# Rounding of the second activation quantization in the feed-forward stage: VectorE or ScalarE

### Which function is being tuned?

```python
def act_quant(x):
    scale = 127.0 / jnp.clip(jnp.max(jnp.abs(x), axis=-1, keepdims=True), 1e-05)
    return jnp.clip(jnp.round(x * scale), -128, 127) / scale
...
h = bit_linear(x, w1)                 # act_quant(x) @ quantized w1, 1024 -> 4096
h = depthwise_conv1d(h.transpose(0, 2, 1), conv_w, conv_b)
h = jax.nn.silu(h.transpose(0, 2, 1))
return bit_linear(h, w2)              # act_quant(h) @ quantized w2, 4096 -> 1024
```

### Which lines change?

The rounding leaves VectorE. ScalarE adds the constant in place in `ct1` (Identity activation with a bias), drains, and subtracts it in a second activation that writes `hqg`. The multiply stays on VectorE. Since `ct1` holds two chunks and is now read by ScalarE, the multiplies of each pair wait until ScalarE has finished the pair before. The `w2` matmuls wait on ScalarE's counter, and the SiLU of the next block, which overwrites `Hb2`, waits for the multiply that read it.

```diff
@@ emit_w2_sub
-                r.wait(r.tensor, ve, ve_hq[2 * glob + 1])
+                r.wait(r.tensor, sc, ve_hq[2 * glob + 1])
@@ emit_conv_silu
-                r.wait(r.scalar, ve, ve_hq[hc])
+                r.wait(r.scalar, ve, ve_hqm[hc])
@@ emit_hq_batch
                 r.wait(r.vector, sc, sc_sil[c0 + 3])
+                r.wait(r.vector, sc, ve_hq[(c0 + 31) % 32])
                 for pair in range(2):
+                    if pair == 1:
+                        r.wait(r.vector, sc, ve_hq[c0 + 1])
+                    mv_h = 0
                     for k in range(2):
                         c = c0 + 2 * pair + k
-                        ve.inc(r.vector.tensor_mul(
+                        mv_h = ve.inc(r.vector.tensor_mul(
                             ct1[:, k * 512:(k + 1) * 512],
                             Hb2[:, c * 512:(c + 1) * 512], S2sb[:, :]))
-                    ve.inc(r.vector.drain())
+                        ve_hqm[c] = mv_h
+                    r.wait(r.scalar, ve, mv_h)
                     for k in range(2):
                         c = c0 + 2 * pair + k
-                        ve_hq[c] = ve.inc(r.vector.tensor_scalar(
+                        sc.inc(r.scalar.activation(
+                            ct1[:, k * 512:(k + 1) * 512],
+                            ct1[:, k * 512:(k + 1) * 512],
+                            AF.Identity, bias=magic_bc[:, 0:1]))
+                    sc.inc(r.scalar.drain())
+                    for k in range(2):
+                        c = c0 + 2 * pair + k
+                        ve_hq[c] = sc.inc(r.scalar.activation(
                             hqg[:, c * 512:(c + 1) * 512],
                             ct1[:, k * 512:(k + 1) * 512],
-                            MAGIC, -MAGIC, ALU.add, ALU.add))
-                    ve.inc(r.vector.drain())
+                            AF.Identity, bias=nmagic_bc[:, 0:1]))
@@ main loop, ahead of emit_hq_batch(t, 0)
-                    r.wait(r.vector, tn, w2_done[t - 1])
+                    r.wait(r.scalar, tn, w2_done[t - 1])
```

More of the change, by code:

```diff
@@ L947, in build_program @@
             ve_hq = [0] * 32
+            ve_hqm = [0] * 32
             tn_cv = [0] * 32
```

### What did one profiled run look like?

How to read it: one execution, slowest core, us unless ns; L and a number is a source line. 1 busy time by engine, 2 the same in 40 slices (tenths; PEclk the granted TensorE clock), 3 DMA queues, 4 the chain that set the end, 5 groups by cost and what they waited for, 6 DMA issues and landing times. The chain is left out here.

```text
span 4674.6 us, 49361 instructions; the slowest of 8 cores (4663.0 to 4674.6 us)
## 1 busy us (share of the span) xinstructions
PE 2802.9 (60%) x17576; PEld 1437.4 (31%) x17576; DVE 1713.7 (37%) x3961; ACT 1035.2 (22%) x1128; POOL 45.5 (1%) x68
## 2 busy tenths in 40 slices
PE   0066546778711216768776366557778636878765
PEld 0022213333411114444442122123334324445442
DVE  1121144332232354646455121132221345655643
ACT  0011113465511122111110011024447331101010
POOL 0000000000000000000000000000000000000000
PEclk9989856656655559888898799756665658989888
DMA  7510012211164303444454400000000012545444
GB/s 128 166 32 18 18 54 91 73 64 46 37 162 132 129 9 73 116 141 131 127 148 140 148 23 19 18 10 19 19 19 1 10 27 68 156 120 158 123 135 153
DMA packets 472110, 380.91 MB, mean 81 GB/s; under 512 B 340674, under 2 KB 373570, under 8 KB 466756
## 3 DMA queue, kind: packets, MB, share of 16 engines
q1 hardware_dynamic: 460612, 335.81, 24.7%
q0 software_dynamic: 11264, 41.95, 2.8%
HBM read 335.77 MB, written 41.94 MB: 81 GB/s over the span
## 5 line engine op out<-in xcount | busy, mean ns | idle before, releaser
L80 ACT ACTIVATE b_pt<-b_lp,b_cb 128x1024 bf16<-128x1024 f32 (+3 forms) x640 | 622.4, 987 | 555.7 <-PE b_lp L80 356.6
L80 PE MATMUL c_op<-c_w2b,c_hq 128*128 128x512 bf16 x2048 | 517.0, 398 | 236.6 <-DMA c_w2b<-w2t_s 168.3
L80 PE MATMUL c_hp<-c_xq,c_w1b 128*128 128x257 bf16 x4096 | 519.4, 282 | 66.9 <-ACT c_H L80 58.4
L80 PE MATMUL b_av<-V,b_pt 128*128 128x65 bf16 x5120 | 375.1, 237 | 209.0 <-ACT b_pt L80 148.6
L80 PEld LDWEIGHTS c_hp<-c_xq,c_w1b 128*128 128x128 bf16 x4096 | 407.8, 101 | 201.8 <-issue 102.9
L80 ACT ACTIVATE c_H<-c_hp,c_cb 128x512 bf16<-128x512 f32 x256 | 176.1, 688 | 1227.6 <-DVE c_H L80 710.3
L80 PEld LDWEIGHTS b_av<-V,b_pt 128*128 128x128 bf16 x5120 | 295.4, 124 | 422.2 <-issue 422.1
L80 PE MATMUL b_lp<-Q,K 64*128 64x512 bf16 x1280 | 369.5, 588 | 11.0 <-DVE x L80 9.3
L80 PEld LDWEIGHTS c_op<-c_w2b,c_hq 128*128 128x128 bf16 x2048 | 197.8, 101 | 533.9 <-issue 340.6
L80 DVE TENSOR_TENSOR c_H<-c_hp,c_g1b 128x514 bf16<-128x514 f32 x256 | 176.8, 691 | 443.0 <-PE c_hp L80 442.8
L80 DVE MEMSET b_pt<- 128x256 bf16 (+2 forms) x192 | 93.1, 485 | 620.2 <-PE b_lp L80 557.5
(11 more groups left out here) (124 smaller groups left out, 2317.9 us busy)
## 6 DMA issues: line engine op xcount, KB each, us to landing
c_w2b<-w2t_s SPq DMA_DIRECT2D x256, 512.0 KB, 5.1
c_w1b<-w1t_s SPq DMA_DIRECT2D x128, 512.0 KB, 4.3
pw_stg<-w SPq DMA_DIRECT2D x32, 1024.0 KB, 4.8
wq_stw<-w SPq DMA_DIRECT2D x16, 2048.0 KB, 9.0
a_xt<-x SPq DMA_DIRECT2D x32, 512.0 KB, 3.5
b_xr<-x SPq DMA_DIRECT2D x32, 512.0 KB, 3.5
out<-c_obf POOLq DMA_DIRECT2D x32, 512.0 KB, 3.8
wq_s<-p_wbf POOLq DMA_DIRECT2D x16, 512.0 KB, 8.0
```

The costliest lines, as they stand in the source:

```text
L80: h = getattr(eng, en["name"])(*en["args"], **en["kwargs"])
```

### How long did it take before?

| what | value |
|---|---|
| time, median of 2 runs | 4716.27 us (4696.1 to 4736.45) |
| profiled execution, its own time / span | 4676.09 us / 4674.6 us |
| PE busy | 2802.9 us (60%) |
| DVE busy | 1713.7 us (37%) |
| ACT busy | 1035.2 us (22%) |

### What happened to the run time?

| | before | after |
|---|---|---|
| time, median | 4697.88 us (10 runs) | 4885.23 us (11 runs) |
| ratio after / before | | 1.04, 95% interval 1.0371 to 1.043 |
| span of the profiled execution | 4674.6 us | 4884.2 us |

The change costs 187 us, and the time lies 0.2 us above the predicted range (4765 to 4885). The loss is more than half as large again as the +120 us that was summed. The sum was added to 4716 us, the median of the two runs known then; the ten runs of the table gave 4698.

A forecast was written before the change was run, and what follows sets the result against it. The prediction took TensorE's order and the w2 transfers to set the pace, with a multiply, add, subtract chain added. It summed 104 - 20 + 36 = +120 us, added to 4716 us, and predicted 4830 us, range 4765 to 4885.

The forecast's parts named there:

- The 98 us that leave VectorE buy little: Whole kernel: VectorE hardly limits woven blocks or last stretches, so taking 98 us of rounding off it gains little.
- The chain of a turn: Woven blocks: scaling 0.7, batch 8.2, SiLU 0.7, w1 matmuls 2.0; 11.6 us, or 14.6 with the running maximum.
- The turn of the kernel before, 10.4 us: Woven blocks before the change: two chunks take 10.4 us, the baseline for 17 us lost per block, 104 for six.
- Slow-clock phases hide perhaps 20 of it: Woven blocks: TensorE's slow-clock phases were to absorb perhaps 20 us of the 104 us added there.
- The stretch behind the last block: After each sequence's last woven block: 16 pairs take 66 us instead of 45, entered as 18 more, 36 for two.
- The counter-case: Transfer waits and slow clocks absorb the woven part, only last stretches remain: about 4755 us; ending within 2% got 37%.

### Why the prediction had the direction and the cause right and the size wrong

The prediction said 4830 us, from a sum of +120: +104 in the blocks where w2 is woven with w1, less 20 that TensorE's slow-clock phases would hide, and +36 in the stretches behind the last blocks. Measured were 4885 us, +187. The forecast started from 4716 us, where ten runs later gave 4698, so it is nearer to the measured time (55 us) than its sum is to the measured loss (67 us); that part is luck. The failed step is the subtraction of 20 us for slow clocks; nothing was hidden, and the woven turns took +130 us and not +84.

The main cause of the 187 us is the order on ScalarE combined with one scratch buffer, not ScalarE's added work. In the woven blocks the quantization of four chunks (a batch) became a series: multiply on VectorE, add and subtract on ScalarE, and the next pair of chunks only when the scratch is free, 8.4 us per batch. The SiLU of the odd chunk stands behind the batch in ScalarE's order, and the w1 matmuls two chunks later wait for it. With the same instructions and only the batch issued in two halves, so that the SiLU stands behind one pair, the ratio to the kernel before fell from 1.04 to 1.0122, 131 us. With the last block of each sequence, where nothing is woven, rounded on VectorE as well, it fell to 1.0016. The two together account for 180 us.

In the first seven turns of the six woven blocks (a turn is the work on two chunks; 42 turns, means of eight cores) TensorE had never waited for ScalarE before the change. After it, it waited 58 us for a SiLU and 56 us for the first rounded pair; with the batch in two halves 15 us and none. Halving the batch removes both waits, so the share of each in the 131 us stays open.

- **"The 98 us that leave VectorE buy little": right.** With 73 of the 98 us on ScalarE and the waits repaired, the kernel takes the time of the kernel before, 1.0016 (0.9984 to 1.0048). In the first seven turns of the woven blocks TensorE waits 73 us for w2 transfers there, 16 for a SiLU and not for VectorE. Before the change it had waited some 13 us for VectorE's quantization, so little was to be had.
- **The chain of a turn: right in kind, 10 us short.** The prediction summed 11.6 us for a plain turn and 14.6 for one with the running maximum (three of seven). The shortest turns of the trace are 11.8 us, and 14.5, 15.1 and 15.1. Two overlapping activations take 1.33 us and not 1.2, so a pair costs 4.27 and not 4.1, and the maximum takes about 3.3 us with its drains, not 3, but only 2.7 the first time, when four of its operations are copies. That is 4 x 0.2 - 0.1 + 2 x 0.5 = 1.7 us per block, 10 us over six.
- **The turn of the kernel before, 10.4 us, read from one turn: too long, which left the difference 15 us too small.** The turns of the kernel before that ran at the full granted clock took 10.04 us in the mean, 422 us for 42 where the prediction had 437.
- **"Slow-clock phases hide perhaps 20 of it": wrong, the step that failed most.** The prediction had no row for it. Before the change the turns below the full granted clock made the 42 turns 21 us longer than they would have been at the pace of the others (443 against 422). After it the 42 turns took 573 us, where the shortest of each kind would give 551.5: 22 us longer. The slow phases cost as much as before and hid nothing. Added up: 104 + 10 + 15 + 1 = 130 us, as measured, where the prediction had 84.
- **The stretch behind the last block: right in kind; a slip of 6 us in the sum.** The prediction put 66 us in place of 45 for 16 pairs and called that "about 18 more", 36 for two sequences; its own figures give 21, or 42. Measured were +44 (151.4 to 195.9 us). A pair takes 4.27 us, so 16 take 68, and TensorE waits for each. With the rounding of this block put back on VectorE alone, the stretch took 151.2 us and the ratio was 1.025.
- **Not in the sum: 24 us.** The last eight turns of a block, which hold no batch, took 15 us more in all, and the passage between blocks 9. In the passage the first batch holds VectorE longer, since its second multiplies wait 2.98 us: the scaling of the first new chunk starts 7.25 us after the batch's first multiply, where it was 6.51, which over six passages makes 4 of the 9. In the last eight turns 10 of the 15 us are in TensorE's own busy time, at a mean granted clock of 0.948 where it was 0.971. All four variants of the changed kernel stayed at 518 to 526 us there, at clocks of 0.951 to 0.964, but they ran on a chip on which the kernel before is 34 us slower and was not profiled. So whether this belongs to the change or to the chip and execution stays open.
- **The counter-case, that waits for transfers and slow clocks absorb the woven part almost wholly: refuted.** It gave 4755 us. The turns lengthened by the chain's full amount, because the wait for the SiLU ends last: in a turn of 15.08 us read from the trace, TensorE waited for it 1.26 us more after the w2 matmuls had finished.

How much the single scratch does by itself: with a second one and ScalarE's order left alone, a batch lasts 6.9 us, the shortest turns are 10.2 us and 12.9 to 13.5 us, the last stretches return to 155.2 us, and the ratio is 1.0143. The two remedies overlap, since either one shortens what the SiLU waits for.

### What carries over to other kernels?

Before work goes to an idle engine, look at what stands behind it in that engine's order, and for which buffer the busy one would now have to wait. Here the idle engine also issued the SiLU that frees TensorE's PSUM buffer, and 336 us of added work cost 187 us when each batch was issued in one piece. Issued in two halves placed between the SiLUs, and with the unwoven block left on VectorE, 249 us of added work cost nothing measurable. A scratch that one engine may reuse in its own order becomes a handshake when a second engine reads it: 2.98 us of waiting per pair here.

A time that is read from one turn, and a discount for which there is no row, deserve a check over many turns before they enter a sum: here they were 15 and 20 us of a shortfall of 67.

### What did the runs show of the hardware?

In one turn of the changed kernel TensorE waited 3.59 us for ScalarE, and the eight w2 matmuls that followed took 3.48 us instead of 1.89. The windows of that turn (columns: stretch, busy time and count of PE, PEld, DVE, ACT and POOL, granted TensorE clock, DMA share, GB/s) show the clock at 0.53 while they ran, near the lower of its two levels, 1.2 of 2.4 GHz, and at 1.00 from 1.2 us behind them:

```profile
1964.20:1968.60 4.40, 0.82 (x5) 0.21 (x3) 1.42 (x3) 2.67 (x4) 0.00 (x0) 0.98 0.67 226
1968.60:1972.10 3.50, 3.48 (x8) 1.00 (x8) 2.94 (x9) 2.13 (x4) 0.00 (x0) 0.53 0.00 0
1973.30:1977.70 4.40, 4.35 (x29) 2.85 (x30) 1.89 (x3) 0.99 (x2) 0.00 (x0) 1.00 0.25 58
2554.00:2635.00 81.00, 48.34 (x138) 15.34 (x137) 25.02 (x44) 42.66 (x64) 0.00 (x0) 0.65 0.30 99
```

In the first half of the first sequence's last stretch it was 0.65 (fourth line), where the kernel before had 0.87, although TensorE had the same 138 matmuls to do and 23 us longer for them. It is no accident of one core or chip. In windows of 58 to 77 us in that stretch of either sequence the eight cores had 0.83 to 0.94 before the change and 0.66 to 0.82 after it; on the other chip, in the first sequence, 0.66 to 0.80 with the batch issued in two halves, which leaves this stretch as changed, and 0.87 to 0.94 with its rounding back on VectorE. Between its groups of eight matmuls TensorE had gaps of 1.9 us (median of all cores), where they had been 1.0 us, and it got the lower clock with the longer ones.

The lower clock came with the waits and was paid for little beyond them. In the 42 turns the mean granted clock fell from 0.975 to 0.904, and TensorE's busy time grew from 378 to 419 us; but the time above the shortest or full-clock turns was 21 us before and 22 us after. In the turn shown the w2 matmuls ended at 1972.1 us and the SiLU at 1973.2, so their slowness was hidden, and in the last stretch the pairs set the pace. With the batch issued in two halves the clock in the 42 turns was 0.967.
